# A gated 3x3 convolution: four 64x64 corners of TensorE with 128-partition evacuation, and the low half subtracted on VectorE

**Trace summary.** The page is one execution under the profiler, slowest core; times in us unless marked ns, Lnnn a source line. Parts: engine busy times, 40 slices in busy tenths (PEclk is TensorE's granted clock), DMA queues, the critical chain, the costliest instruction groups (busy, mean ns, idle before and its releaser), DMA issues.

```text
span 2210.2 us, 27329 instructions
## 1 busy us (share of the span) xinstructions
PE 1822.1 (82%) x8114; PEld 761.2 (34%) x8114; DVE 1943.6 (88%) x2808; ACT 1387.8 (63%) x1348; POOL 789.2 (36%) x402
## 2 busy tenths in 40 slices
PE   4999999999999998999999999899999995343333
PEld 2444344334433443433343434343344342000000
DVE  4799999999999999999999999999999997675666
ACT  3656666666666666666666666666666664675666
POOL 3344444444444444444444444444444442000000
PEclk9999999999999999999999999999999997555555
DMA  8899898888888988888888988898998875999999
GB/s 188 196 218 212 211 213 211 213 212 210 213 211 214 216 207 209 213 211 213 209 213 211 213 209 214 209 214 208 219 214 186 177 156 170 371 240 382 422 420 333
DMA packets 185331, 507.43 MB, mean 230 GB/s; under 512 B 21648, under 2 KB 55440, under 8 KB 171088
## 3 DMA queue, kind: packets, MB, share of 16 engines
q1 hardware_dynamic: 185296, 507.01, 88.8%
HBM read 162.33 MB, written 126.35 MB: 131 GB/s over the span
## 4 chain that ended last, share of the span: by engine, by line
DVE 62%; issue 12%; DMA 9%; POOL 7%; SPq 4%; PE 3%; ACT 1%; DVEq 1%; POOLq 0%; ACTq 0%
DVE S L802 11%; DVE F L803 11%; DVE Y L839 8%; DMA MK<-mask_dram 8%; DVE Tc L800 6%; POOL pw L698 5%; DVE bn L741 3%; DVE bn L757 3%; DVE bn L742 3%; DVE bn L756 3%; DVE Y L821 3%; DVE XN L790 2%; DVE MK L813 2%; SPq L440 2%; PE conv L491 1%
## 5 line engine op out<-in xcount | busy, mean ns | idle before, releaser
L491 PE MATMUL conv<-U,wst 128*128 128x496 f16 (+3 forms) x5120 | 1211.9, 389 | 5.5 <-DMA V<-XH 5.5
L491 PEld LDWEIGHTS conv<-U,wst 128*128 128x128 f16 x5120 | 507.3, 101 | 665.8 <-issue 107.7
L682 POOL TENSOR_TENSOR XL<-XN,XH 128x1024 f16<-128x1024 f32 x128 | 345.4, 2720 | 253.6 <-ACT XH L581 253.6
L600 ACT ACTIVATE Y<-Y 128x1024 f32<-128x1024 f32 x128 | 135.3, 1057 | 464.1 <-DVE Y L821 464.1
L590 ACT ACTIVATE F<-conv,bias,unscale 64x1024 f32<-64x1024 f32 x256 | 307.4, 1201 | 128.1 <-PE conv L491 123.4
L491 PE MATMUL conv<-Z,wst 128*128 128x496 f16 (+1 forms) x1536 | 382.3, 385 | 0.0
L698 POOL TENSOR_TENSOR pw<-ve,power 128x4 f32<-128x4 f32 x67 | 124.8, 1862 | 656.8 <-DVE ve L782 656.8
L691 POOL TENSOR_TENSOR X<-X,H 128x1024 f32<-128x1024 f32 x128 | 302.2, 2361 | 158.8 <-DVE H L805 158.8
L591 ACT ACTIVATE S<-conv,bias,unscale 64x1024 f32<-64x1024 f32 x256 | 307.5, 1201 | 3.4
L592 ACT ACTIVATE Tc<-conv,bias_half,unscale 64x1024 f32<-64x1024 f32 x256 | 304.4, 1189 | 0.0
L839 DVE TENSOR_SCALAR Y<-X,norm 128x1024 f32<-128x1024 f32 x128 | 222.7, 1779 | 73.5 <-POOL norm L700 42.7
(11 more groups left out here) (111 smaller groups left out, 1296.2 us busy)
## 6 DMA issues: line engine op xcount, KB each, us to landing
Z<-XH SPq DMA_DIRECT2D x256, 272.0 KB, 5.4
V<-XH SPq DMA_DIRECT2D x256, 271.5 KB, 5.4
X<-in_x SPq DMA_DIRECT2D x128, 512.0 KB, 6.2
x_dram<-X SPq DMA_DIRECT2D x56, 1024.0 KB, 4.5
X<-x_dram SPq DMA_DIRECT2D x46, 1024.0 KB, 9.9
U<-XH SPq DMA_DIRECT2D x128, 289.0 KB, 5.3
U<-XL SPq DMA_DIRECT2D x128, 289.0 KB, 5.3
MB<-mask_dram SPq DMA_DIRECT2D x128, 256.0 KB, 6.9
```

The costliest lines, as they stand in the source:

```text
L491: last = mm(square(conv[:, image, :])[:, top:bottom, left:right], wst[:, p, :], padded[:, top + ky - above:bottom + ky - above, left + kx: ...
L682: nc.gpsimd.tensor_tensor(inner(XL, k), square(XN[:, k, :]), inner(XH, k), ALU.subtract)\
```

**Timings so far.**

| engine | busy us | share of the span | instructions |
|---|---|---|---|
| TensorE matmul (PE) | 1822.1 | 82% | 8114 |
| VectorE (DVE) | 1943.6 | 88% | 2808 |
| ScalarE (ACT) | 1387.8 | 63% | 1348 |
| GpSimd (POOL) | 789.2 | 36% | 402 |

**Computes.**

```python
def _L0_conv_ref(x, conv_w, conv_b, h0):      # conv_w: (192, 64, 3, 3)
    y = conv(x, conv_w, padding=1) + conv_b
    f_gate, i_gate, h_tilde = split(y, 3)     # 64 channels each
    diff = f_gate - i_gate
    log_f = log_sigmoid(diff); log_i = log_f - diff
    ...                                       # h_t = f h_(t-1) + (1 - f) g(h_tilde), along the steps
    return h

def _L1_conv_ref(x):
    m = (x.sum(axis=1) != 0)                  # mask by pixel
    ...                                       # mean and variance over the masked pixels of all images
    return where(m, x / sqrt(var + eps), x)

x = x + _L0_conv_ref(_gn(x), conv_w, conv_b, h0)   # _gn: group norm, 32 groups of 2 channels
x = x + _L1_conv_ref(_gn(x))
```

**Modification.** The matmuls contract over 64 partitions and give 64 outputs each. A unit is now one part (f or h_tilde) of one half (16 rows) of all four images, and its four corners read XH or XL in place; the operand copies are gone. The two images of tile 1 lie the other way round in the state than in the input, so the raw input of tile 1 has its own buffer XA. Evacuations cover 128 partitions and both tiles. The two normalisations move from VectorE to ScalarE (`normal`, `normal2`), and the low half from GpSimd to VectorE. The state, the sum X and their passes are cut by pixel half instead of by tile. Each engine's order of pieces in a step changes. The input of the last 12 steps, instead of 8, stays in SBUF.

```diff
-LAST = 4
+LAST = 8
 RESIDENT = XRING + LAST
-LOOP_END = GROUPS - 8
-EARLY = 10
+LOOP_END = GROUPS - RESIDENT
+EARLY = 6
+BACK = RESIDENT
 GN_EPS, BN_EPS = 1e-5, 1e-3
 XSCALE = 512.0
 WSCALE = 4096.0
-COPIES = 6
-
-
-
-
-PASSES = ([("parts", 0, t, t) for t in (4, 0, 1, 2, 3, 5, 6, 7, 8)] + [("rows", 1, t, t + 3) for t in range(3)]
-          + [("columns", 1, 6, 7), ("parts", 1, 8, 8)])
+TAP_ORDER = (4, 0, 1, 2, 3, 5, 6, 7, 8)
+
+
+PASSES = [(wpart, xpart, t) for wpart, xpart in ((0, 0), (0, 1), (1, 0)) for t in TAP_ORDER]
...
         X = sb("X", [128, RESIDENT * TILES, PX])
+        XA = sb("XA", [128, 2, PX])
         XN = sb("XN", [128, TILES, PX])
-        XH = sb("XH", [128, TILES, PP], f16)
-        XL = sb("XL", [128, TILES, PP], f16)
-        U = sb("U", [128, 8, PP], f16)
-        Z = sb("Z", [128, 8, SIDE * PAD], f16)
-        V = sb("V", [128, 8, SIDE * PAD], f16)
+        XH = sb("XH", [128, 2 * TILES, PP], f16)
+        XL = sb("XL", [128, 2 * TILES, PP], f16)
...
-        conv = ctx.enter_context(nc.psum_tensor("conv", [128, 2, PX], f32))
+        conv = ctx.enter_context(nc.psum_tensor("conv", [128, 3, PX], f32))
...
+        def raw_tile(g, k):
+
+            return XA[:, g.slot(2), :] if k else x_tile(g, 0)
+
+        def pixels(t, h):
+
+            return t[:, :, h * HALF:(h + 1) * HALF]
+
+        def x_pixels(g, h):
+            slot = TILES * x_slot(g)
+            return pixels(X[:, slot:slot + TILES, :], h)
+
+        def bank_pair(part, h):
+
+            return 0 if part == 0 else 1 + h
 
...
+                wait_all((s["xn_ready"], (g + -2).value(TILES, TILES)))
                 slot = TILES * x_slot(g)
-                for image in range(2):
-                    sp.dma_start(X[rows_of(image), slot:slot + TILES, :], images_of(x_v, g, image))\
+                for half in range(2):
+                    sp.dma_start(X[rows_of(half), slot:slot + TILES, :], images_of(x_v, g, half))\
                         .then_inc(loaded[g.slot(XRING)], 16)
-
-            def copies(g):
-
-                if not g.exists():
-                    return
-                wait_all((s["xl_ready"], g.value(TILES, TILES)),
-                         (s["conv_done"], (g + -2).value(4, 4)))
-                n, used, below = SIDE * PAD, SIDE * PAD - 2, 2 * PAD
-                for image in range(2):
-                    done, slot = copied[g.slot(2)][image], operand_slot(g, image, 0)
-                    both, of = slice(slot, slot + TILES), rows_of(image)
-                    sp.dma_start(U[0:CH, both, :], XH[of, :, :]).then_inc(done, 16)
-                    sp.dma_start(U[CH:128, both, :], XL[of, :, :]).then_inc(done, 16)
-                    sp.dma_start(Z[0:CH, both, 0:n], XH[of, :, 0:n]).then_inc(done, 16)
-                    sp.dma_start(Z[CH:128, both, 0:n], XH[of, :, PAD:PAD + n]).then_inc(done, 16)
-                    sp.dma_start(V[0:CH, both, 0:used], XH[of, :, below:below + used]).then_inc(done, 16)
-                    sp.dma_start(V[CH:128, both, 0:used], XH[of, :, below + 1:below + 1 + used]).then_inc(done, 16)
+                for half in range(2):
+                    sp.dma_start(XA[rows_of(half), g.slot(2), :], step_of(x_v[2 + half], g))\
+                        .then_inc(loaded[g.slot(XRING)], 16)
 
...
             def step(g):
-                copies(g + 1)
+                store(g + -1)
                 store_mask(g + -2)
-                store(g + -1)
+                spread_mask(g + -2)
                 load(g + 3)
-                spread_mask(g + -2)
 
...
-            def unit(g, k, image):
-
-                if not g.exists():
-                    return
-                if k == 0:
-                    wait(pe, copied[g.slot(2)][image], g.round(2, 16 * COPIES, 16 * COPIES))
-                wait(pe, s["evac_done"], g.value(4, 2 * k + image - 1))
-                slot = operand_slot(g, image, k)
-                for p, (operand, _, tap, other) in enumerate(PASSES):
-                    (ky, kx), (ky2, kx2) = divmod(tap, 3), divmod(other, 3)
-                    above = 2 if operand == "columns" else 0
-                    padded = dict(parts=U, rows=Z, columns=V)[operand][:, slot, :].rearrange("p (a b) -> p a b", b=PAD)
-                    left, right = int(kx == kx2 == 0), SIDE - int(kx == kx2 == 2)
-                    for h in range(2):
-                        top, bottom = h * ROWS, (h + 1) * ROWS
-                        if h == 0 and ky == ky2 == 0:
-                            top += 1
-                        if h == 1 and ky == ky2 == 2:
-                            bottom -= 1
-                        last = mm(square(conv[:, image, :])[:, top:bottom, left:right], wst[:, p, :],
-                                  padded[:, top + ky - above:bottom + ky - above, left + kx:right + kx],
-                                  start=(p == 0), stop=(p == len(PASSES) - 1))
+            f_due, hid_due = pe.alloc_register("f_due"), pe.alloc_register("hid_due")
+
+            def wait_due(semaphore, due, g, known):
+
+                if g.i is None:
+                    wait(pe, semaphore, known)
+                else:
+                    pe.wait_ge(semaphore, due)
+                    pe.reg_add(due, due, 1)
+
+            def unit(g, part, h):
+
+                if not g.exists():
+                    return
+                pair = conv[:, bank_pair(part, h), :]
+                top_row, outs = h * ROWS, slice(CH * part, CH * (part + 1))
+                for n, (wpart, xpart, tap) in enumerate(PASSES):
+                    ky, kx = divmod(tap, 3)
+                    top, bottom = int(h == 0 and ky == 0), ROWS - int(h == 1 and ky == 2)
+                    left, right = int(kx == 0), SIDE - int(kx == 2)
+                    for k, from_half, to_half in ((0, 0, 0), (0, 1, 1), (1, 0, 1), (1, 1, 0)):
+                        to = pair[rows_of(to_half), k * HALF:(k + 1) * HALF]
+                        source = (XH, XL)[xpart][rows_of(from_half), TILES * g.slot(2) + k, :]
+                        last = mm(square(to)[:, top:bottom, left:right],
+                                  wst[rows_of(from_half), TAPS * wpart + tap, outs],
+                                  source.rearrange("p (a b) -> p a b", b=PAD)[
+                                      :, top_row + top + ky:top_row + bottom + ky, left + kx:right + kx],
+                                  start=(n == 0), stop=(n == len(PASSES) - 1))
                 last.then_inc(s["conv_done"], 1)
 
...
 
             def step(g):
+
+                if g.exists():
+                    wait(pe, s["xl_ready"], g.value(TILES, TILES))
+                    wait_due(s["f_done"], f_due, g, g.value(2, 0))
                 unit(g, 0, 0)
+                if g.exists():
+                    wait_due(s["hid_done"], hid_due, g, g.value(2, -1))
                 channel_sums(g + -2)
+                unit(g, 1, 0)
+                if g.exists():
+                    wait_due(s["f_done"], f_due, g, g.value(2, 1))
                 unit(g, 0, 1)
-                unit(g, 1, 0)
+                if g.exists():
+                    wait_due(s["hid_done"], hid_due, g, g.value(2, 0))
                 average(g)
                 unit(g, 1, 1)
...
+            def normal(g, k):
+
+                if not g.exists():
+                    return
+                wait(act, s["r_ready"], (g + -2).value(1, 3))
+                wait(act, s["xl_ready"], g.value(TILES, k - TILES + 1))
+                nc.scalar.activation(XN[:, k, :], raw_tile(g, k), ACT.Identity, scale=norm[:, 1, k:k + 1],
+                                     bias=norm[:, 2, k:k + 1]).then_inc(s["xn_ready"], 1)
+
             def high(g, k):
 
                 if not g.exists():
                     return
                 wait(act, s["xn_ready"], g.value(TILES, k + 1))
-                before = g + -1
-                for image in range(2):
-                    wait(act, copied[before.slot(2)][image], before.round(2, 16 * COPIES, 16 * COPIES))
-                nc.scalar.activation(inner(XH, k), square(XN[:, k, :]), ACT.Copy).then_inc(s["xh_ready"], 1)
-
-            def gates(g, k, image):
-
-                if not g.exists():
-                    return
-                wait(act, s["conv_done"], g.value(4, 2 * k + image + 1))
-                wait(act, s["h_ready"], g.value(TILES, k - TILES + 1))
-                to, a, b = rows_of(image), slice(0, CH), slice(CH, 128)
-                nc.scalar.activation(F[to, k, :], conv[a, image, :], ACT.Sigmoid, bias=bias[a, :], scale=unscale[a, :])
-                nc.scalar.activation(S[to, k, :], conv[b, image, :], ACT.Sigmoid, bias=bias[b, :], scale=unscale[b, :])
-                nc.scalar.activation(Tc[to, k, :], conv[b, image, :], ACT.Identity, bias=bias_half[b, :],
-                                     scale=unscale[b, :]).then_inc(s["evac_done"], 1)
+                wait(act, s["conv_done"], (g + -2).value(4, 4))
```

(253 more changed lines are left out.)

55 lines of the change are left out of this document (23 added, 32 removed).

**After the run.** Change in run time: +9.6%.

The changed kernel takes 2430.94 us (median of four runs, 2422.86 to 2432.63), beside 2210.28 us (median of four) for the kernel before on the same chip. It is slower by 221 us. The ratio estimated from the single runs is 1.096, 95% interval 1.0904 to 1.1015; the two medians by themselves give 1.0998.

What follows compares the result with a forecast made beforehand. A loop through VectorE, GpSimd and ScalarE was to bound the step at 32.6 us instead of 28.5: some 250 us more over 62 steps, some 10 given back by the output stage, so 2450 us, range 2350 to 2580.

Steps and rivals of the forecast that it cites:

- The ring: VectorE's 23 us, then GpSimd, normalising and evacuations on ScalarE (9.2 us) and 0.4 us hand-overs in line: 32.6 us a step.
- VectorE's 23 us: VectorE's work in a step after the change, with one add of H still colliding with it.
- Two terms: GpSimd's power 1.93 us, 2.7 with its products; ScalarE's four normalising passes of 1.05 us, 4.1 us as summed.
- The sum over the steps: 32.6 us a step instead of 28.5, over 62 steps: some 250 us added.
- The 10 us: Output stage after the steps: fetching a little less, it gives back some 10 us.
- TensorE as no bound: 432 corner matmuls a step for 112; four corners at once cost 108 slots, about what the kernel before pays.
- The rival by which corners run two at a time: TensorE would take about 46 us a step and the time would pass 3200 us; chance one in ten.
- The other side that the prediction named: With the chain hidden, VectorE and TensorE at about 25 us a step: near 2000 us; faster given 0.13.
- one such collision: In VectorE's 23 us a step, one add of H on GpSimd still collides with VectorE's work.

**Why the prediction was right.**

**The main cause.** The new order of the pieces made two chains of work stand in line that had overlapped. VectorE's last piece of a step, the end of the statistics, releases GpSimd's power; that releases ScalarE's four normalising passes; behind these, in ScalarE's in-order list, stand the evacuations (passes that take TensorE's result out of PSUM) for which VectorE's first piece of the next step, the recurrence, waits. VectorE is therefore idle 8.7 us in a step of 31.98 us, and over the execution it waits 557 us at that place, for 5.5 us before. Putting these evacuations ahead of the normalising passes gave back 112 us. Putting, besides, VectorE's statistics of the sum X ahead of those of the newly loaded input gave back 274 us in all, and the kernel took 2156.6 us, 2.7% less than the kernel before. VectorE's work did fall with the change (its busy time from 1943.6 to 1690.9 us); the waits took more than that.

**The ring was forecast, and holds.** The prediction put VectorE's 23 us, 2.7 us of GpSimd, 4.1 us of normalising, 2.4 us of evacuation and 0.4 us of hand-overs in line, 32.6 us a step. Measured in the traced step, hand-overs included: 23.3, 1.8, 4.5 and 2.3 us, 31.98 us in all. Two normalising passes of 1.23 us more in the ring cost 153.9 us over the execution (2584.8 us); two evacuations of 1.2 us more at a place where ScalarE idles cost nothing (2423.7 us for 2430.9).

**Two terms were off in size, in opposite directions.** GpSimd's power was taken from the trace before at 1.93 us. There it ran while VectorE was in a pass with two inputs from SBUF, the masked product of the second row below; in the ring VectorE is idle, and it took 1.01 us, 1.8 us with what follows it, for the forecast 2.7. That the pass made it longer was not tested by itself. The normalising passes were put at 1.05 us, the duration of ScalarE's plain copy to float16; with scale and bias by partition they took 1.23 to 1.24 us, 4.5 us for the four.

```profile
1025.20 1.93 POOL L698 TENSOR_TENSOR pw<-ve,power 128x4 f32<-128x4 f32 x1 [10.14 <-DVE ve L782]
1025.04 1.22 DVE L821 SCALAR_TENSOR_TENSOR Y<-MB,Y 128x1024 f32<-128x1024 bf16 x1
```

**The sum over the steps was too high, the ends too low, and the errors partly cancelled.** Between the first and the last `recur` (the recurrence on VectorE) lie 63.5 steps; that stretch took 1799.2 us before and 2002.2 us after, 203 us more, where some 250 were forecast. The average step is 31.5 us and not 32.6: the traced step is 31.98 us, and the last ones, with no load and no input statistics, are shorter, down to 24.6 us. The stretch behind the last `recur` was to be some 10 us shorter, with less to fetch; it is 14.7 us longer (374.2 for 359.5). That the forecast of 2450 us came within 20 us of 2430.9 is therefore in part luck: 47 us too much in the steps against 25 us too little behind them.

The 10 us had no ground. Four more steps' input stays in SBUF, but the change also fetches four fewer steps ahead (`EARLY` is 6 for 10), so the output stage fetches 46 steps in both kernels, and the row of these fetches is the same word for word:

```profile
X<-x_dram SPq DMA_DIRECT2D x46, 1024.0 KB, 9.9
```

From its first write of a result to the end the output stage takes 331.9 us, for 321.3 before, at 349 GB/s for 360. By these numbers it moves some 116 MB either way (an estimate), and it accounts for 10.6 of the 14.7 us. Why the transfers run slower there stays open.

**TensorE as no bound was right.** The forecast was that the 432 small matmuls of a step, each on a 64x64 corner of the array, run four at a time and so cost about what the kernel before pays. They do: 36 of them, nine sets of four, take 1.95 us from the first start to the next group's start, 217 ns a set. A single matmul on the whole array took 218 ns in the kernel before (18 in 3.92 us).

```profile
1013.13 2.13 PE L482 MATMUL conv<-XL,wst 64*64 64x512 f16 x36
1015.08 2.13 PE L482 MATMUL conv<-XH,wst 64*64 64x512 f16 x36
...
1019.00 4.08 PE L491 MATMUL conv<-U,wst 128*128 128x512 f16 x18
1022.92 1.50 PE L491 MATMUL conv<-Z,wst 128*128 128x496 f16 x6
```

With a third of the matmuls left out the changed kernel took 2420.7 us for 2430.9. The rival by which corners run two at a time and cost 46 us a step fell with that: TensorE was busy 23.6 us in the 32 us from 1016 to 1048. The Trainium skill, TensorEngine Tiling (Array Packing), Restrictions and Gotchas, says that different row tiles cannot access the same PSUM bank simultaneously. Here the first two corners of a set read different row halves and write one bank, on different halves of its partitions, and the whole set of four still takes 217 ns, so for this pattern the trace does not agree, and the measurement decides.

**The other side that the prediction named is real.** It said that with the chain hidden the kernel would come near 2000 us. Loosened by the two changes of order it took 2156.6 us, faster than before. The rest of the way was not reached: 3.8 us a step of VectorE's wait for the evacuation stayed (83.5 us over 22 steps), now with ScalarE waiting for TensorE's last unit of the step. Leaving out a third of the matmuls as well took off only another 24.6 us (2132.0 us), while VectorE's busy time rose to 89% of the window, with some of its passes held up by GpSimd's add of H.

**What the prediction had not seen.** The same normalising passes close a second ring, through the load: the second normalisation (`normal2`) must have read a slot of the buffer before the next input may overwrite it, and the statistics of that input come before the end of VectorE's step. In the changed kernel VectorE never waits for the load in the window; once the first ring was loosened, it waited 2.7 us a step for it, and the gain was 112 instead of the 210 us or more then expected. With the statistics in the other order that wait all but vanished (3.5 us in the window, for 54.2), and the time fell by another 162 us.

**What to carry to other kernels.**

When work moves between in-order engines, write down for each engine what its first piece of a step waits for and what its last piece releases, and follow that around until it returns: where such a ring is longer than the busiest engine's work, the ring sets the step. Falling busy shares with a longer span are a sign of it in a profile, and one wait that grew from almost nothing, here from 5.5 to 557 us, names the place. Before a change is given up for it, try another order with the same instructions; and after one ring is loosened, look for the next through the same pieces.

**What the runs showed of the hardware.**

- In these traces GpSimd's add of H and VectorE's passes with two tensors from SBUF take turns. In the changed kernel the add (128 x 1024, float32) took 2.38 us beside an idle VectorE. Begun 0.02 us behind the first masked product, which kept its 1.22 us, it took 3.43 us; the second product, begun while the add ran, took 3.38 us and ended 1.07 us after it:

```profile
1010.92 2.38 POOL L720 TENSOR_TENSOR X<-X,H 128x1024 f32<-128x1024 f32 x1
...
1022.79 1.22 DVE L848 SCALAR_TENSOR_TENSOR Y<-MB,Y 128x1024 f32<-128x1024 bf16 x1
1022.81 3.43 POOL L720 TENSOR_TENSOR X<-X,H 128x1024 f32<-128x1024 f32 x1 [9.51 <-DVE H L832]
...
1023.93 3.38 DVE L848 SCALAR_TENSOR_TENSOR Y<-MB,Y 128x1024 f32<-128x1024 bf16 x1
```

  The Trainium skill, GPSIMD Engine Reference, Key points, names contention with VectorE instructions that have two SBUF inputs; the trace agrees. The prediction had counted one such collision in VectorE's 23 us.

- TensorE's granted clock falls in some steps of the changed kernel. After TensorE had idled 5.14 us, its next 36 corner matmuls took 3.63 us, at a granted clock of 0.50 (the level of 1.2 GHz) between 1035.70 and 1038.70 us, and the 36 behind them 2.12 us at 1.00 (2.4 GHz):

```profile
1035.20 0.49 PE L495 MATMUL stat<-mv,staying 128*128 128x8 f32 x2 [5.14 <-DVE mv L795]
1035.63 3.63 PE L482 MATMUL conv<-XH,wst 64*64 64x512 f16 x36
1039.09 2.12 PE L482 MATMUL conv<-XL,wst 64*64 64x512 f16 x36
```

  In the window 800 to 1400 the granted clock is 0.92 for 0.98 before. No cost of it shows here: with a third of the matmuls left out the changed kernel took 2420.7 us for 2430.9. With both rings loosened the clock is 0.98 again.
